# A decoder layer with a mixture of experts on one core: expert ranks counted tile by tile, rows scattered inside the decoder loop

## What was changed

Each of the 16 experts gets a DRAM region of its own for its sorted rows, so a row's place needs only its rank within the expert. The rank is counted as the loop runs: the router makes a one-hot, a per-expert membership and a running count for its tile, two small matmuls in the next step turn them into ranks, and four DVE operations turn those into row numbers. GpSimd then scatters the x2 tile from SBUF inside the decoder loop, which has one more step for this. Behind the loop, a short table of the expert and first row of each of the 144 tiles is built; GpSimd writes zeros behind the end of each region by 16 indirect stores. The expert pass reads each tile at a row number loaded into a register. The second matrix of the shared expert is contracted in three parts (128, 128, 96) in place of four of 88. The decoder loop's body holds four steps in place of two. The diff is cut to its core.

```diff
@@ -48,7 +48,10 @@
 RING = 4
 SPARE_ROWS = P
 SUMS = 2
-ZERO_COLS = 1197
+REGION = TOKENS + P
+EMPTY_ROWS = EXPERTS * P
+EMPTY_AT = EXPERTS * REGION
+ZERO_COLS = 1064
 SUM_ZERO_COLS = 1056
 FINAL_ROWS = (4,) * 7 + (2, 2)
...
         fin_stored = [sem(f"fin_stored{k}") for k in range(2)]
-        HEAD_STEPS, LAST = 6, TILES + 4
-        LOOP_END = 30
+        HEAD_STEPS, LAST = 2 * RING, TILES + 5
+        LOOP_END = TILES - RING
         def steps(eng, emit):
             for i in range(HEAD_STEPS):
                 emit(Tile(0, i), i)
-            with eng.Fori(HEAD_STEPS // 2, LOOP_END // 2) as pair:
-                for c in range(2):
-                    emit(Tile(pair, c), None)
+            with eng.Fori(HEAD_STEPS // RING, LOOP_END // RING) as lap:
+                for c in range(RING):
+                    emit(Tile(lap, c), None)
             for i in range(LOOP_END, LAST):
                 emit(Tile(0, i), i)
...
-                    if i == 0:
-                        sp.wait_ge(S["zero_ready"], 1)
-                    sp.dma_start(fill[:, bass.ds(t.n * ZERO_COLS, ZERO_COLS)], zeros[:]).then_inc(S["zero_in"], 16)
+                    for lo, hi in WS2_PIECES:
+                        j, k = lo // HALF, lo // P
+                        sp.dma_start(ws2[lo - k * P:hi - k * P, k], a["ws2"][lo - j * HALF:hi - j * HALF, j])\
+                            .then_inc(S["shared_in"], 16)
+                if i is not None and HEAD_STEPS - N_FILLS <= i < HEAD_STEPS:
+                    at = (i - HEAD_STEPS + N_FILLS) * ZERO_COLS
+                    sp.wait_ge(S["zero_ready"], 1)
+                    sp.dma_start(fill[:, at:at + ZERO_COLS], zeros[:]).then_inc(S["zero_in"], 16)
...
                 n, k, t = turn * RING + c, c % RING, turn + c // RING
                 free(sp, S["ex_t_mm"], n - 3)
                 free(sp, S["ex_dest"], n - 3)
-                sp.dma_start(row_in[:, k], sorted_dram[bass.ds(n * P, P), :]).then_inc(ex_row_loaded[k], 16)
+                start = nc.sync.value_load(row_start[0:1, bass.ds(n, 1)], min_val=0, max_val=EMPTY_AT + EMPTY_ROWS - P)
+                sp.dma_start(row_in[:, k], sorted_dram[bass.ds(start, P), :]).then_inc(row_loaded[k], 16)
...
+            def ranks(t):
+                pe.wait_ge(S["seen_ready"], t.n + 1)
+                free(pe, S["exp_route"], t.n + 1)
+                at = slice(EXPERTS, 2 * EXPERTS)
+                mm(ps_c[:, at], before[:], member[:, t.slot], start=True, stop=False)
+                mm(ps_c[:, at], ones_b[:], seen[:, t.slot], start=False, stop=True).then_inc(S["rank_mm"], 1)
...
-            pe.wait_ge(S["onehot_ready"], 2)
-            for bank, left in ((ps_b, ones_b), (ps_a, before)):
-                for k in range(TOPK):
-                    last = mm(bank[:], left[:], onehot[:, :, k], start=(k == 0), stop=(k == TOPK - 1))
+            mm(ps_b[:, 0:EXPERTS], ones_b[:], member[:, (TILES - 1) % 2], start=True, stop=False)
+            mm(ps_b[:, 0:EXPERTS], ones_b[:], seen[:, (TILES - 1) % 2], start=False, stop=True).then_inc(S["rank_mm"], 1)
+            def entries_to_rows():
+                pe.wait_ge(S["entries_wide"], 1)
+                for w in range(2):
...
-                        last = mm(ps_a[:, 0:DIM], hidden_t[:, (c - 1) % 2, j], ws2[:, j], start=(j == 0), stop=(j == 3))
+                    for j in range(3):
+                        k = min(P, SHARED - j * P)
+                        last = mm(ps_a[:, 0:DIM], hidden_t[0:k, (c - 1) % 2, j], ws2[0:k, j], start=(j == 0), stop=(j == 2))
                     last.then_inc(S["sh_down_mm"], 1)
-            pe.wait_ge(S["shared_in"], 32)
-            transpose_rows("sh", row_loaded, 0, 0, 0)
-            pe.wait_ge(S["pos_ready"], 1)
...
@@ -940,10 +981,19 @@
                                            k[:, 0:m].unsqueeze(1).broadcast_to(shape), ALU.mult)
                 last.then_inc(S["qk_prod"], 1)
+            def scatter(t):
+                alone(pool, S["pos_ready"], t.n + 1, S["pool_waited"])
+                alone(pool, S["routed"], t.n + 1, S["pool_waited"])
+                for j in range(TOPK):
+                    g.indirect_dma_start(out=sorted_dram, out_offset=bass.IndirectOffsetOnAxis(ap=pos[:, t.ring, j:j + 1], axis=0),
+                                         in_=x2[:, t.ring], in_offset=None).then_inc(sent[t.ring], 16)
...
-                    pool.wait_ge(S["topidx_ready"], d.n + 1)
-                    g.tensor_copy(chosen[:, bass.ds(d.n, 1), TOPK:2 * TOPK].rearrange("p a k -> p (a k)"), top[:, 0:TOPK])
-                    g.tensor_copy(chosen[:, bass.ds(d.n, 1), 0:TOPK].rearrange("p a k -> p (a k)"), top_idx[:, 0:TOPK])\
+                    alone(pool, S["topidx_ready"], d.n + 1, S["pool_waited"])
+                    g.tensor_copy(x2[:, d.ring, DIM:DIM + TOPK], top_idx[:, 0:TOPK])
+                    g.tensor_copy(x2[:, d.ring, DIM + TOPK:DIM + 2 * TOPK], top[:, 0:TOPK])
+                    g.tensor_copy(x2[:, d.ring, DIM + 2 * TOPK:], token_row[:, bass.ds(d.n, 1), :].rearrange("p a k -> p (a k)"))\
                         .then_inc(S["routed"], 1)
             steps(pool, emit)
-            pool.wait_ge(S["pos_ready"], 1)
-            pool.wait_ge(S["zero_in"], 16 * N_FILLS)
-            def scatter(turn, c, i):
-                n, k, t = turn * RING + c, c % RING, turn + c // RING
-                free(pool, sent[k], t * (16 * TOPK))
-                g.tensor_copy(row_in[:, k, DIM:], chosen[:, bass.ds(n, 1), :].rearrange("p a k -> p (a k)"))
-                g.tensor_copy(pos_in[:, k], pos[:, bass.ds(n, 1), :].rearrange("p a k -> p (a k)"))\
-                    .then_inc(S["pos_staged"], 1)
-                alone(pool, S["pos_staged"], n + 1, S["pool_waited"])
-                alone(pool, row_loaded[k], (t + 1) * 16, S["pool_waited"])
-                for j in range(TOPK):
-                    g.indirect_dma_start(out=sorted_dram, out_offset=bass.IndirectOffsetOnAxis(ap=pos_in[:, k, j:j + 1], axis=0),
-                                         in_=row_in[:, k], in_offset=None).then_inc(sent[k], 16)
-            for i in range(RING):
-                scatter(0, i, i)
-            with pool.Fori(1, TILES // RING) as turn:
-                for c in range(RING):
-                    scatter(turn, c, None)
-            pool.wait_ge(S["sum_zeroed"], 16 * (N_SUM_FILLS + 1))
+            alone(pool, S["tail_ready"], 1, S["pool_waited"])
+            for e in range(EXPERTS):
+                g.indirect_dma_start(out=sorted_dram, out_offset=bass.IndirectOffsetOnAxis(ap=tail[:, e:e + 1], axis=0),
+                                     in_=zeros[:, 0:ROW], in_offset=None).then_inc(S["tails_in"], 16)
+            pool.wait_ge(S["zero_in"], 16 * (N_FILLS + N_SUM_FILLS + 1))
             for k in range(RING):
                 pool.wait_ge(base_stored[k], 16 * (TILES // RING))
...
-            def choices(lo, hi):
-                wide = [P, hi - lo, TOPK, EXPERTS]
-                dve.wait_ge(S["routed"], hi)
-                v.tensor_tensor(onehot[:, lo:hi], chosen[:, lo:hi, 0:TOPK].unsqueeze(3).broadcast_to(wide),
-                                iota_e[:].unsqueeze(1).unsqueeze(1).broadcast_to(wide), ALU.is_equal)\
-                    .then_inc(S["onehot_ready"], 1)
+                dve.wait_ge(S["topidx_ready"], n)
+                wide = [P, TOPK, EXPERTS]
+                v.tensor_tensor(onehot[:, t.slot], top_idx[:, 0:TOPK].unsqueeze(2).broadcast_to(wide),
+                                iota_e[:].unsqueeze(1).broadcast_to(wide), ALU.is_equal).then_inc(step, 1)
+                yield
+                dve.wait_ge(step, at + 13)
+                with nc.allow_low_precision(reason="sums of at most four zeros and ones"):
+                    v.tensor_reduce(member[:, t.slot], onehot[:, t.slot].rearrange("p k e -> p e k"), axis=X, op=ALU.add)\
+                        .then_inc(step, 1)
+                yield
+                dve.wait_ge(step, at + 14)
+                v.tensor_tensor(seen[:, 1 - t.slot], seen[:, t.slot], member[:, t.slot], ALU.add).then_inc(S["seen_ready"], 1)
+                yield
+            def positions(t, i):
+                n = t.n + 1
+                if live(i, 4):
+                    dve.wait_ge(S["logit_mm"], t.n + 2)
+                step, at = S["pos_step"], t.n * 2
+                dve.wait_ge(S["rank_mm"], n)
+                v.tensor_tensor(row_of[:], ps_c[:, EXPERTS:2 * EXPERTS], region[:, 0], ALU.add).then_inc(S["rank_read"], 1)
+                yield
+                dve.wait_ge(S["rank_read"], n)
+                wide = [P, TOPK, EXPERTS]
+                v.tensor_tensor(row_at[:], onehot[:, t.slot], row_of[:].unsqueeze(1).broadcast_to(wide), ALU.mult)\
+                    .then_inc(step, 1)
+                yield
+                dve.wait_ge(step, at + 1)
+                v.tensor_reduce(pos_f[:], row_at[:], axis=X, op=ALU.add).then_inc(step, 1)
+                yield
+                dve.wait_ge(step, at + 2)
```

(108 more changed lines are left out.)

115 lines of the change are left out of this document (67 added, 48 removed).

## The program it belongs to

```python
x = _layernorm(x + _L0_attn_ref(x, Wqkv, bqkv, Wout, bout))
x = _layernorm(x + _L0_xattn_ref(x, ctx_2048, wq, bq, wkv, bkv, wp, bp))
x = _layernorm(x + _L0_ffn_ref(x, Wg, W1, W3, W2, Ws1, Ws3, Ws2))
...
scores = jax.nn.softmax(xt @ Wg.T, axis=-1)
sg = scores.reshape(T, G, E // G)                 # 16 experts in 4 groups
group_scores = sg.max(axis=-1)
gidx = jax.lax.top_k(group_scores, TOPK_G)[1]     # the best 2 groups
masked = jnp.where(gmask[:, :, None], sg, -jnp.inf).reshape(T, E)
topi = jax.lax.top_k(masked, TOPK)[1]             # the best 4 experts
weights = jnp.take_along_axis(scores, topi, axis=1) * ROUTE_SCALE
h = jax.nn.silu(jnp.einsum('td,eid->eti', xt, W1)) * jnp.einsum('td,eid->eti', xt, W3)
expert_out = jnp.einsum('eti,edi->etd', h, W2)    # 176 hidden columns per expert
y = jnp.einsum('etd,te->td', expert_out, combine)
z = jax.nn.silu(xt @ Ws1.T) * (xt @ Ws3.T) @ Ws2.T   # shared expert, 352 hidden columns
```

## The kernel as it stood

| what | value |
|---|---|
| time, median of 3 | 1249.68 us (1249.44 to 1250.91) |
| profiled execution: time, span | 1251.27 us, 1249.5 us |
| busy, PE (matmul) | 986.0 us, 79% |
| busy, DVE | 783.2 us, 63% |
| busy, POOL (GpSimd) | 672.9 us, 54% |
| busy, ACT | 460.8 us, 37% |
| chain that ended last | PE 42%, DVE 21%, issue 15%, POOL 12%, DMA 6%, ACT 3% |

### Profiler output for the unedited kernel

The page is one execution under the profiler, slowest core; times in us unless marked ns, Lnnn a source line. Parts: engine busy times, 40 slices in busy tenths (PEclk is TensorE's granted clock), DMA queues, the critical chain, the costliest instruction groups (busy, mean ns, idle before and its releaser), DMA issues.

```text
span 1249.5 us, 25132 instructions
## 1 busy us (share of the span) xinstructions
PE 986.0 (79%) x6234; PEld 716.1 (57%) x6265; DVE 783.2 (63%) x2586; ACT 460.8 (37%) x1219; POOL 672.9 (54%) x824
## 2 busy tenths in 40 slices
PE   4687677788777787777398888859999999999930
PEld 2455455566555565555265555637777777776720
DVE  4678678888888888887642222226556556555544
ACT  1365365555555555554121111112222222222214
POOL 4544435554445554541166666646666666655644
PEclk9788788988888988886689999979999999999975
DMA  3155511222111222132023343336666666666667
GB/s 102 65 164 186 144 68 45 73 73 73 69 58 55 73 73 73 69 150 79 26 99 136 136 137 131 124 94 106 106 105 106 105 106 106 106 106 100 108 165 268
DMA packets 95166, 130.15 MB, mean 104 GB/s; under 512 B 11370, under 2 KB 81261, under 8 KB 94790
## 3 DMA queue, kind: packets, MB, share of 16 engines
q1 hardware_dynamic: 66958, 89.25, 22.6%
q0 software_dynamic: 26880, 36.32, 17.1%
q10 hardware_dynamic: 1296, 4.19, 0.8%
HBM read 56.76 MB, written 72.96 MB: 104 GB/s over the span
## 4 chain that ended last, share of the span: by engine, by line
PE 42%; DVE 21%; issue 15%; POOL 12%; DMA 6%; ACT 3%; POOLq 0%; DVEq 0%; SPq 0%; ACTq 0%
PE ps_a L703 9%; POOL sorted_rows L982 8%; PE ps_qkv L694 6%; PE ps_score L694 6%; DVE ps_qkv L1126 6%; PE ps_a L606 5%; PE ps_c L572 4%; PE ps_kv L630 3%; PE ps_c L638 2%; DMA xt_in<-in_x_t 2%; DMA sum_rows<-prod,sum_row 2%; DMA out_rows<-k_blk 2%; POOL rstd L928 1%; PE ps_a L566 1%; PE ps_qkv L473 1%
## 5 line engine op out<-in xcount | busy, mean ns | idle before, releaser
L1003 POOL DMA_INDIRECT sum_rows<-prod,sum_row x144 | 223.2, 1550 | 154.1 <-DVE sum_row L1400 106.5
L939 POOL TENSOR_TENSOR prod<-qk 128x256 f32<-128x256 f32 (+3 forms) x128 | 192.4, 1538 | 24.0 <-ACT qk L729 21.7
L982 POOL DMA_INDIRECT sorted_rows<-k_blk,pos_in x128 | 123.8, 967 | 60.9 <-issue 32.1
L729 ACT ACTIVATE k_blk<-ps_kv 128x256 f32<-128x256 f32 x176 | 67.6, 384 | 221.3 <-PE ps_kv L630 221.2
L703 PE MATMUL ps_a<-w,c_prob_t 88*128 x576 | 148.3, 379 | 0.7 <-DVE c_prob_t L1385 0.7
L926 POOL TENSOR_TENSOR veps<-mv,eps 128x1 f32<-128x1 f32 x64 | 12.1, 189 | 241.1 <-DVE mv L1172 221.4
L703 PEld LDWEIGHTS ps_a<-w,c_prob_t 88*128 88x128 f32 x576 | 109.1, 190 | 39.3 <-issue 10.2
L1385 DVE COPY c_prob_t<-ps_c 88x256 f32<-88x256 f32 (+1 forms) x176 | 81.7, 464 | 45.8 <-PE ps_c L638 40.8
L630 PE MATMUL ps_kv<-ident,k_blk 128*128 128x128 f32 x352 | 71.3, 284 | 49.5 <-DMA k_blk<-x_rows 25.9
L1126 DVE TENSOR_REDUCE ps_qkv<-prod 128x16 f32<-128x256 f32 (+3 forms) x128 | 98.7, 817 | 14.6 <-POOL prod L939 11.3
L694 PE MATMUL ps_qkv<-w,k_blk 128*128 x288 | 98.5, 465 | 0.0
(11 more groups left out here) (211 smaller groups left out, 2147.5 us busy)
## 6 DMA issues: line engine op xcount, KB each, us to landing
sorted_rows<-zeros SPq DMA_DIRECT2D x32, 598.5 KB, 3.1
k_blk<-sorted_rows SPq DMA_DIRECT2D x144, 133.0 KB, 2.2
w<-in_w SPq DMA_DIRECT2D x3, 2816.0 KB
w<-sum_rows SPq DMA_DIRECT2D x14, 512.0 KB, 5.5
sum_rows<-zeros SPq DMA_DIRECT2D x8, 528.0 KB, 4.6
xt_in<-in_x_t SPq DMA_DIRECT2D x32, 128.0 KB, 2.4
ctx_in<-in_ctx_t SPq DMA_DIRECT2D x32, 128.0 KB, 2.4
x_in<-in_x SPq DMA_DIRECT2D x32, 128.0 KB, 2.1
```

Of the source, the lines that this page charges most:

```text
L939: last = g.tensor_tensor(products(t, r), q[:, 4 * r:4 * r + 4].unsqueeze(2).broadcast_to(shape), k[:, 0:m].unsqueeze(1).broadcast_to(shape ...
L982: g.indirect_dma_start(out=sorted_dram, out_offset=bass.IndirectOffsetOnAxis(ap=pos_in[:, k, j:j + 1], axis=0), in_=row_in[:, k], in_offse ...
L1003: g.indirect_dma_start(out=sum_dram[c % SUMS], out_offset=bass.IndirectOffsetOnAxis(ap=sum_row[:, k:k + 1], axis=0), in_=down[:, k], in_of ...
```

## Expected

GpSimd's scatters were taken to bound the shared pass and VectorE's in-order work to be on the decoder loop's chain; 43 + 7 - 43 = 7 us saved, giving 1242 us, between 1215 and 1270.

## On the chip

Change in run time: +4.7%.

| what | before | after |
|---|---|---|
| time, median | 1249.56 us (1246.33 to 1250.91, 4 runs) | 1306.86 us (1306.3 to 1309.97, 4 runs) |
| ratio to before, 95% interval | | 1.0468 [1.0442, 1.0493] |
| span of the profiled execution | 1249.5 us | 1304.5 us |
| last routing operation of the loop | 613.4 us | 737.1 us |
| first product of the shared pass | 627.4 us | 739.9 us |

The times of the stages are starts read from the timelines of both traces. The decoder loop is 123.7 us longer. The gap between it and the shared pass shrank from 14.0 to 2.8 us, the shared pass with the hand-over to the experts from 202.4 to 147.7 us, and the rest by 2.8 us: 123.7 - 11.2 - 54.7 - 2.8 = 55.0 us.

What follows compares the result with a forecast made beforehand.

Steps and rivals of the forecast that it cites:

- 7 us of gain: Whole kernel: 43 us plus 7 us saved, less 43 us in the decoder loop, giving 1242 us; faster 0.60.
- the forecast for the loop: Decoder loop: added VectorE operations cost 51 us, minus some 8 us of savings, so 43 us longer.
- an added operation costs what its size says: Decoder loop, VectorE: small operations priced from rows of 0.17 to 0.22 us, 0.23 us each with the following step.
- seven added VectorE operations: Decoder loop: three at the router's tail, four in the position part; 1.6 us per tile, 51 us over 32.
- The savings taken off: Decoder loop: some 8 us less, for fewer loop ends and zero stores that go away.
- 43 us saved in the shared pass: Shared pass: without scatters TensorE sets the pace, 4.3 to 4.6 us per tile against GpSimd's 5.8, over 32 tiles.
- 7 us ahead of it: Between last routing operation and first shared product: position arithmetic for all tiles shrinks, perhaps half of 14.0 us saved.
- The scatters inside the loop cost what was said: Decoder loop, GpSimd: scatters need about 5 us per step and fit in 6.9 us per tile of waiting.
- The way to a slower time that the prediction named: Decoder loop: scatters exceed GpSimd's idle time, delaying the norm's chain 1 us per step, about 1272 us; slower 0.32.

## Review

### Why the prediction of a small gain was wrong

**The main cause.** The change puts small VectorE operations with their data in SBUF into a stretch in which GpSimd multiplies tiles in SBUF for 6.0 us per step. The cast of the four row numbers (1.94 us in the median, 0.17 us with GpSimd idle) and the product that gathers the rows (0.76 us against 0.22 us) wait for the GpSimd instruction under way, and VectorE's order of work is on the chain there. With the cast's input moved to PSUM the kernel took 1276.0 us in place of 1306.9 us, and with the gathering product's second input there too, 1256.7 us: 50 of 57 us. In the kernel before, one added cast of 128x4 numbers per step cost 32.4 us with its input in SBUF (1279.95 against 1247.58 us) and 1.6 us, no measurable difference, with its input in PSUM.

The two waits are most of the loss, not all of the miss: with both tiles in PSUM the kernel is still 9 us slower than the kernel before (1256.67 against 1247.58 us, ratio 1.0071 [1.0047, 1.0096]), where 7 us of gain were forecast. In the profiled execution of the kernel with both tiles in PSUM the last routing operation starts at 681.3 us, 67.9 us later than the 613.4 us of the kernel before; the forecast for the loop was 43 us.

**The step that failed: an added operation costs what its size says.** The prediction took 0.23 us for each of seven added VectorE operations, from rows of small operations at the loop's last step, 1.6 us per tile, and 43 us for the loop after some savings. Of the sum, 43 us saved in the shared pass and 7 us ahead of it less 43 us in the loop, this last term failed. The loop became 123.7 us longer, 4.76 us per step in the middle (17.07 to 21.83 us). On the chain of the kernel after, the seven take 3.4 us per step over the same 16 steps: the cast 1.6, the gathering product 0.9, the other five together 0.9. The durations it started from were right: six of the seven have a minimum of 0.16 to 0.26 us and the cast 0.17 us. They came from a stretch in which GpSimd was idle. The savings taken off were not seen either: four steps per turn of the loop in place of two, alone in the kernel before, took 5 us more and not less (1251.74 against 1246.69 us), and no run tested the zero stores. The trace of before held the warning: the rounding of the quantised input, 128x256, took 0.35 us at the fastest and 0.67 us in the median, and its long form ran beside GpSimd's addition in SBUF.

```profile
L1121 DVE TENSOR_SCALAR x_round<-x,x_inv x32: 354/666/780, 44.5 to 581.4; 128x256 f32<-128x256 f32 x32
```

The Trainium skill says in SBUF — State Buffer, section SBUF: two separate sides, that whichever starts first has the shared port pair for its whole instruction and the other blocks. The casts here agree: they end with GpSimd's instruction, not after a fixed time.

**Where the 4.76 us per step went.** The two waits are 2.12 us of it, by the two runs with tiles in PSUM (21.83 to 20.56 to 19.71 us). The remaining 2.64 us were not taken apart by runs; the chains of the kernel before and of the one with both tiles in PSUM, over the same 16 steps, show three pieces. The added operations are 1.2 us per step there. Time in which the chain waits for nothing that the trace shows grew from 3.6 to 4.3 us; most of that is the start of a turn of the loop (a turn is one pass through its body of four steps), where VectorE stands for 2.8 to 3.2 us while instruction packets move, and the step takes 22.0 us against 18.6 to 19.5 us. And TensorE's part grew from 4.0 to 4.4 us, as it runs at a lower clock: the transposes of the self attention's output take 0.70 us on the chain of the kernel after and 0.45 us before, and between 400 and 500 us the granted clock was 0.75 of full speed, against 0.90. Ahead of these transposes TensorE waited 2.3 to 2.6 us before and 4.7 to 6.2 us after, save for 2.7 to 3.0 us in the steps that start a turn. The wait alone does not explain the clock: with both tiles in PSUM it was 2.3 to 3.4 us, and the clock between 400 and 500 us was still 0.77. A line of the kernel after from the timeline of PE, and one window of the kernel before and of the kernel after (us, PE, PEld, DVE, ACT, POOL busy, then PEclk, DMA share, GB/s):

```profile
458.44 0.69 PE L584 MATMUL ps_a<-ident,attn 128*128 128x128 f32 x2 [5.32 <-DVE attn L1191]
```
```profile
400.00:500.00 100.00, 79.03 (x686) 58.45 (x690) 82.83 (x277) 57.23 (x151) 50.72 (x77) 0.90 0.20 68
```
```profile
400.00:500.00 100.00, 69.18 (x575) 48.67 (x577) 82.39 (x249) 43.26 (x116) 61.02 (x85) 0.75 0.14 46
```

**Why removing the cast's wait gave 31 us and not 50.** Before that run, a saving of 1.75 us in each of 30 steps was expected, which was too much. In the five steps that start a turn of the loop VectorE is late by 2.9 us or more already, GpSimd's products are over when the cast comes, and it waits for nothing. The timeline of the kernel after in such a step:

```profile
340.68 1.88 DVE L1160 TENSOR_REDUCE ps_qkv<-prod 128x16 f32<-128x256 f32 x3 [2.93 <-issue]
...
344.31 0.17 DVE L1359 CAST pos<-pos_f 128x4 uint32<-128x4 f32 x1
```

That step took 22.75 us, and 22.76 us in the kernel with the cast's input in PSUM; the other steps in the middle of the loop fell by about 1.6 us each, from between 21.0 and 22.3 us to between 19.3 and 20.6 us. These 16 steps in the middle gave 20.3 of the 30.8 us; the steps ahead of them and behind them gave less each, and why was not looked for. The idle time at the turn and the wait on GpSimd cover each other, which is also why the idle time shows in full only once the waits are gone. What exactly makes a turn late stays open: the kernel before with four steps in its loop's body had no such step. The Trainium skill, Runtime: NRT & Kernel Launch, section Instruction fetch mechanics, says that a taken branch whose target is outside the instructions at hand forces a fetch before execution goes on; the packets in the long steps fit that, and no run here varied the size of the body with the added operations in it.

**The shared pass was forecast right in its mechanism and low in its size.** The prediction said that GpSimd's scatters bound it (5.8 us per tile), that TensorE would set the pace at 4.3 to 4.6 us, and that 43 us would be saved. GpSimd's pace before was 6.1 us per tile, TensorE's after is 4.21 us, and the stretch from the first shared product to the first expert product lost 54.7 us. With the contraction in four parts the pace is 4.75 us.

**The gap between the loop and the shared pass** was to shrink by 7 us and shrank by 11.2 us, from 14.0 to 2.8 us, because the table of tiles is built while the first shared product runs.

**The scatters inside the loop cost what was said,** 989 ns each, and GpSimd still waits 5.4 us per tile for the norm's mean behind them. The way to a slower time that the prediction named, scatters that take more than GpSimd's idle time, is not what happened: the 1272 us given for it rests on the wrong engine. Most of the loss is VectorE waiting for GpSimd's older work, the products of the self attention, which the change did not touch.

### What to carry to other kernels

Before a VectorE operation is added beside busy GpSimd work, look where its inputs lie and not only at its size: with two inputs in SBUF, or as a copy or cast from SBUF to SBUF, it can wait out the GpSimd instruction under way, here up to 1.8 us for 0.17 us of work. A few columns of PSUM for the small intermediate took 50 us off this kernel. Take the price of an operation from rows in the stretch where it will run, and compare its fastest and its median duration: a gap between them was such a wait here, which the profile books as busy time and not as idle time.

### What the runs showed of the hardware

- A VectorE cast of 128x4 numbers took 0.15 us with its source in PSUM and 1.36 us in the median with its source in SBUF, at the same place beside the same GpSimd product.
- A running count of 128x16 with both inputs in SBUF took 0.17 us in half of the tiles and 0.70 to 0.74 us in the other half, where it ended 0.02 us after a GpSimd product.
- A reduce of 64 columns in SBUF, directly between two operations that waited, took 0.22 us in every step.
- A loop body of four steps with the added operations let VectorE stand 2.8 to 3.2 us once per turn, from the second turn on, with instruction packets moving; four steps without the added operations did not.
